# Image tokens, retention attention and routed experts on one core: the PSUM banks split three and five, the expert biases loaded later, the last tiles chosen in the last turn, and new order tables

### Which function is being tuned?

```python
h = patches @ W.T + b                     # 64 images, 196 patches of 768 values, to D = 192
h = concat([cls, h], 1) + pos_embed       # 197 rows per image
h = concat([h, txt], 1)                   # T = 229 rows per image

x = layernorm(h)                          # attention: H = 6 heads, DQK = 128, DV = 64
Q, K = xpos(x @ Wq, +1), xpos(x @ Wk, -1)
scores = einsum('bihd,bjhd->bhij', Q, K) * DQK ** -0.5 * decay_mask(T)
o = groupnorm(einsum('bhij,bjhv->bihv', scores, x @ Wv))     # per image and head
h = h + (o * silu(x @ Wg)) @ Wo

x = layernorm(h)                          # experts: E = 8 of inner size 96, each token takes 2
w, idx = gate(x)                          # softmax, the best 2 of 4 groups, then the best 2 experts
def expert(x, W1, B1, W3, B3, W2, B2):
    return swiglu((x @ W1 + B1) * (x @ W3 + B3)) @ W2 + B2
h = h + sum_k w_k * expert_k(x) + shared_expert(x)
```

### What does the change do?

- `psA` has three banks and `psF` five. Projections go round three banks; `mix`, `head_sums` and the second half of the turned tokens use bank 2 of `psA`. In `psF` `g_turn` writes bank 3 and `down` has bank 4 for itself, so that `down` waits for the reader of the `down` before it, and `x_in` and `turn_2` no longer wait for a `down`.
- The biases of the first expert layer were loaded by 36 DMAs into `qk` ahead of the later pieces of weights. They now come by 6 DMAs after all other constants, into tensors that nothing uses yet, are rounded by ScalarE ahead of `gate_tanh.0` of the first turn, and their low part is taken by VectorE ahead of `gate_mul.2` of that turn. Row 0 of `w_2`, one of those places, is loaded after that.
- The choice of the flush's tiles (`pick.27` to `pick.43`) is made in the last turn's own steps, and no longer after all turns. The fills no longer wait for the scatters; the first fetch of the flush does.
- The flush works off 27 tiles, still in 14 groups (28 entries are chosen).
- The five order tables are new.

The diff; lines that only follow from a new bank number or name are mostly left out.

```diff
 
 TILES = 7
-FLUSH_TILES = 28
+FLUSH_TILES = 27
+FLUSH_SLOTS = 28
 XROUND = 4
 GROUPS = 6
...
     if name in EMBEDDING:
         return p < PAIRS - 1
-    if name == "pick" and at[0] >= PICKS_ALL and p == LAST:
-        return False
     if name in EXPERTS or (name in BY_GROUP and at[0] in SHARED_GROUPS):
...
 TENSOR = in_order("""
-    project.0  project.1  turn_2.late  project.2  project.3  low_2.late  project.4  project.5  up.0  project.6
-    project.7  up.1  project.8  project.9  project.10  project.11  project.12  project.13  score.0.0  g_turn.0
-    score.0.1  score.1.0  x_in.0  score.1.1  project.14  x_low.0  score.2.0  project.15  up.2  mix.0.0  g_turn.1
-    score.2.1  mix.0.1  down.0  up.3  score.3.0  score.3.1  mix.1.0  down.1  g_turn.2  score.4.0  mix.1.1  pos
-    score.4.1  score.5.0  down.2  score.5.1  gate_in.0  g_turn.3  mix.2.0  mix.2.1  x_in.1  gate_in.1  head_sums
-    x_low.1  gate_in.2  up.4  embed.0  embed.1  g_turn.4  up.5  attn_out.0  attn_out.1  down.3  turn_1  down.4
-    g_turn.5  low_1  down.5
+    project.0  project.1  project.2  project.3  turn_2.late  project.4  low_2.late  project.5  project.6  project.7
+    up.0  project.8  project.9  project.10  up.1  project.11  project.12  project.13  project.14  g_turn.0  project.15
+    x_in.0  score.0.0  score.0.1  down.0  x_low.0  score.1.0  score.1.1  up.2  score.2.0  mix.0.0  mix.0.1  score.2.1
+    score.3.0  up.3  mix.1.0  score.3.1  score.4.0  mix.1.1  score.4.1  g_turn.1  pos  score.5.0  score.5.1  down.1
+    mix.2.0  g_turn.2  gate_in.0  mix.2.1  g_turn.3  down.2  x_in.1  gate_in.1  head_sums  x_low.1  gate_in.2  up.4
+    embed.0  embed.1  down.3  up.5  g_turn.4  down.4  attn_out.0  attn_out.1  turn_1  g_turn.5  low_1  down.5
 """)
 
 
 SCALAR = in_order("""
-    lo_1.late  norm_2.late  change.0  scaled.5.late  change.1  hi_2.late  change.2  change.3  lo_2.late  change.4
-    change.5  half.0  logits.0  change.6  change.7  logits.1  half.1  change.8  change.9  tanh.0  exp  value.0
-    value.1  change.10  g_copy.0  change.11  x_hi.0  x_lo.0  tanh.1  value.2  value.3  half.2  g_copy.1  retained.0
-    half.3  tanh.2  g_copy.2  retained.1  tanh.3  scaled.2  copy  g_copy.3  retained.2  x_hi.1  x_lo.1  half.4
-    scale_a.0  gate_tanh.0  gate_tanh.1  scale_b.0  scale_b.1  scale_a.1  tanh.4  scale_b.2  scale_a.2  gate_tanh.2
-    g_copy.4  half.5  norm_1  tanh.5  scaled.3  hi_1  scaled.4  g_copy.5
+    change.0  change.1  norm_2.late  change.2  change.3  hi_2.late  change.4  change.5  lo_2.late  change.6  change.7
+    half.0  logits.0  change.8  change.9  scaled.5.late  half.1  change.10  logits.1  change.11  tanh.0  value.0
+    value.1  g_copy.0  value.2  exp  value.3  x_hi.0  x_lo.0  half.2  tanh.1  retained.0  half.3  tanh.2  retained.1
+    g_copy.1  tanh.3  g_copy.2  g_copy.3  retained.2  x_hi.1  x_lo.1  gate_tanh.0  gate_tanh.1  gate_tanh.2  half.4
+    scaled.2  copy  scale_a.0  scale_b.0  scale_b.1  tanh.4  scale_a.1  scale_b.2  scale_a.2  scaled.3  g_copy.4
+    scaled.4  half.5  norm_1  tanh.5  hi_1  g_copy.5  lo_1
 """)
 
 
@@ -196,26 +194,27 @@
 TINY = -float(2.0 ** -126)
 ONE_BITS = 0x3F800000
 VECTOR = in_order("""
-    pick.38.late  pick.39.late  pick.40.late  pick.41.late  pick.42.late  cos.0  sin.0  cos.1  sin.1  pick.43.late
-    cos.2  sin.2  cos.3  sin.3  cos.4  pick.0  cos.5  prod.0  sin.4  clip_e.0  sin.5  clip_o.0  cos.6  pick.1  cos.7
-    sin.6  sin.7  lin.0  pick.2  cos.8  prod.1  cos.9  pick.3  glu.0  sin.8  sin.9  masked.0.0  pick.4  cos.10
-    masked.0.1  pick.5  clip_o.1  cos.11  masked.1.0  pick.6  clip_e.1  pick.7  sin.10  pick.8  lin.1  pick.9
-    masked.1.1  pick.11  fate.0  pick.12  glu.1  pick.13  sin.11  pick.14  pick.15  prod.2  pick.17  clip_o.2
-    clip_e.2  finish.0  masked.2.0  masked.2.1  lin.2  pick.18  masked.3.0  glu.2  pick.19  prod.3  masked.3.1
-    clip_e.3  finish.1  masked.4.0  pick.20  clip_o.3  pick.21  masked.4.1  lin.3  pick.22  pick.23  masked.5.0
-    pick.24  pick.25  glu.3  pick.26  masked.5.1  variance.0  variance.1  pick.27  pick.28  variance.2  factors.0
-    fate.1  factors.1  factors.2  prod.4  pick.29  clip_o.4  gate_mul.0  clip_e.4  lin.4  glu.4  tokens.0  gate_mul.1
-    pick.30  pick.31  gate_mul.2  pick.32  tokens.1  stats_1  prod.5  pick.33  add_attn.0  pick.34  clip_e.5  pick.35
-    add_attn.1  clip_o.5  pick.36  lin.5  stats_2  glu.5  pick.37
+    pick.32.late  add_attn.1.late  stats_2.late  cos.0  pick.33.late  cos.1  sin.0  sin.1  pick.34.late  cos.2  sin.2
+    cos.3  sin.3  cos.4  sin.4  cos.5  sin.5  cos.6  cos.7  sin.6  pick.35.late  sin.7  pick.36.late  pick.37.late
+    prod.0  pick.38.late  cos.8  cos.9  pick.39.late  sin.8  clip_o.0  sin.9  clip_e.0  pick.40.late  cos.10  lin.0
+    cos.11  pick.41.late  pick.42.late  glu.0  pick.43.late  pick.0  prod.1  pick.1  pick.2  pick.3  clip_o.1  pick.4
+    clip_e.1  fate.0  masked.0.0  pick.5  masked.0.1  pick.6  sin.10  pick.7  lin.1  pick.8  pick.9  pick.11  pick.12
+    masked.1.0  pick.13  finish.0  masked.1.1  prod.2  pick.14  masked.2.0  pick.15  clip_e.2  masked.2.1  clip_o.2
+    lin.2  pick.17  masked.3.0  sin.11  glu.1  pick.18  masked.3.1  glu.2  masked.4.0  pick.19  prod.3  masked.4.1
+    clip_o.3  pick.20  clip_e.3  masked.5.0  lin.3  masked.5.1  pick.21  glu.3  pick.22  pick.23  finish.1  pick.24
+    pick.25  pick.26  variance.0  pick.27  variance.1  pick.28  pick.29  pick.30  variance.2  prod.4  factors.0
+    gate_mul.0  factors.1  gate_mul.1  factors.2  tokens.0  clip_e.4  clip_o.4  lin.4  gate_mul.2  fate.1  glu.4
+    tokens.1  stats_1  add_attn.0  pick.31  prod.5  clip_e.5  clip_o.5  lin.5  glu.5
 """)
 
 GPSIMD = in_order("""
-    rstd_2.late  add.3.late  by_sin.0  by_sin.1  by_sin.2  by_sin.3  add.4.late  by_sin.4  by_sin.5  add.5.late
-    by_sin.6  by_sin.7  by_sin.8  by_sin.9  add.6.late  by_sin.10  by_sin.11  scatter.0  scatter.1  add.0  scatter.2
-    gn_rstd  add.1  scatter.3  scatter.4  gated.0  gated.1  gated.2  scatter.5  scatter.6  rstd_1  scatter.7  add.2
+    add.2.late  scatter.7.late  add.3.late  rstd_2.late  by_sin.0  by_sin.1  add.4.late  by_sin.2  by_sin.3
+    add.5.late  by_sin.4  by_sin.5  by_sin.6  by_sin.7  by_sin.8  by_sin.9  by_sin.10  add.6.late  by_sin.11
+    scatter.0  scatter.1  scatter.2  scatter.3  scatter.4  scatter.5  gn_rstd  add.0  scatter.6  add.1  gated.0
+    gated.1  gated.2  rstd_1
 """)
 SYNC = in_order("""
-    fetch.0  fetch.1  fetch.2  fetch.3  load  store.0  fetch.4  store.1  fetch.5  fetch.6  text
+    fetch.0  fetch.1  load  fetch.2  fetch.3  fetch.4  fetch.5  fetch.6  store.0  store.1  text
 """)
 
...
 LAST_SHARED = [step[1] for step in TENSOR if step[0] == "up" and step[1] in SHARED_GROUPS][-1]
 GROUP_ORDER = [step[1] for step in TENSOR if step[0] == "up"]
 TURNED = [step for step in TENSOR
-          if step[0] in ("x_in", "g_turn", "pos", "turn_2") or step in (("embed", 0), ("attn_out", 0))]
-DOWNED = [step for step in TENSOR
-          if step[0] in ("x_in", "down", "turn_2") or step in (("embed", 1), ("attn_out", 1))]
-
-FLUSH_GROUPS = FLUSH_TILES // 2
-FLUSH_ROUNDS = FLUSH_TILES // XROUND
+          if step[0] in ("x_in", "pos", "turn_2") or step in (("embed", 0), ("attn_out", 0))]
+COPIED = [step for step in TENSOR
+          if step[0] in ("x_in", "g_turn", "turn_2") or step in (("embed", 1), ("attn_out", 1))]
+
+FLUSH_GROUPS = (FLUSH_TILES + 1) // 2
+FLUSH_ROUNDS = FLUSH_SLOTS // XROUND
 
 
...
-FLUSH_DOWNED = [step for step in FLUSH_TENSOR if step[0] in ("x_in", "down")]
+FLUSH_TURNED = [step for step in FLUSH_TENSOR if step[0] == "x_in"]
+FLUSH_COPIED = [step for step in FLUSH_TENSOR if step[0] in ("x_in", "g_turn")]
 
 
...
 
         slots = nc.dram_tensor("slots", (SLOT_ROWS, ROW), F32).ap()
         out_rows = a["out"].rearrange("i t d -> (i t) d")
-        psA = ctx.enter_context(nc.psum_tensor("psA", [P, 4, 512], F32))
-        psF = ctx.enter_context(nc.psum_tensor("psF", [P, 4, 512], F32))
+        psA = ctx.enter_context(nc.psum_tensor("psA", [P, 3, 512], F32))
+        psF = ctx.enter_context(nc.psum_tensor("psF", [P, 5, 512], F32))
 
 
...
         LN_OPS = 2 * CH + 1
         GN_OPS = 6
         X1_HI = 4
-        TOK_CONSTS, ATTN_CONSTS, FFN_CONSTS = 6, 5, 11
+        TOK_CONSTS, ATTN_CONSTS, FFN_CONSTS = 6, 5, 12
         SET_ZERO = 4
         SET_TOK = 8
-        SET_ATTN = 11
-        SET_ALL = 18
+        SET_ATTN = 10
+        SET_BIAS = 17
+        SET_ALL = 24
         ROWS_PICK, ELEMENT_PICK = 39, 34
 
-        bias_f = qk_flat[:, 0:FFC]
-        BIASES = [k * I + (E if k else 0) for k in range(4 * NE)]
-        strict_f = xt[:, XROUND - 1, 0:P]
-
-        J0 = FLUSH_TILES
+        strict_f = hb_flat[:, PIECE:PIECE + P]
+        bias_at = [(w_2[0:1, :], 0, 2 * NE), (xt[:, :, :].rearrange("p a b -> p (a b)")[0:1, :], 18, 8),
+                   (gT[:, :, :].rearrange("p a b -> p (a b)")[0:1, :], 26, 5),
+                   (trial[:, :, :].rearrange("p a b -> p (a b)")[0:1, :], 31, 2), (cmp[0:1, :], 33, 2),
```

(122 more changed lines are left out.)

44 lines of the change are left out of this document (20 added, 24 removed).

### What does the profiler show before the change?

The page is one execution under the profiler, slowest core; times in us unless marked ns, Lnnn a source line. Parts: engine busy times, 40 slices in busy tenths (PEclk is TensorE's granted clock), DMA queues, the critical chain, the costliest instruction groups (busy, mean ns, idle before and its releaser), DMA issues. The chain is left out here.

```text
span 2612.8 us, 50884 instructions
## 1 busy us (share of the span) xinstructions
PE 2240.2 (86%) x12896; PEld 1958.1 (75%) x12896; DVE 1580.7 (60%) x4994; ACT 1589.0 (61%) x3899; POOL 1312.1 (50%) x1155
## 2 busy tenths in 40 slices
PE   2789998989999899898999989989999989887554
PEld 1678787878888788787888778878888878776343
DVE  3556676666676666666666666666667667664221
ACT  3446666666666666666666766666666666664232
POOL 0344556655555555655555555655555554663233
PEclk7999999999999999999999999999999999997685
DMA  5301222222212222222212222222222222222222
GB/s 140 110 28 49 55 53 51 58 57 57 49 39 56 53 53 51 55 57 57 57 33 55 56 51 49 55 59 57 56 44 46 54 54 51 49 40 41 59 46 29
DMA packets 162217, 141.64 MB, mean 54 GB/s; under 512 B 20756, under 2 KB 155349, under 8 KB 162166
## 3 DMA queue, kind: packets, MB, share of 16 engines
q1 hardware_dynamic: 114310, 89.95, 12.8%
q0 software_dynamic: 47856, 51.08, 11.4%
HBM read 78.66 MB, written 66.01 MB: 55 GB/s over the span
## 5 line engine op out<-in xcount | busy, mean ns | idle before, releaser
L797 POOL TENSOR_TENSOR swap<-swap,rot_tab 128x458 f32<-128x458 f32 x384 | 452.0, 1219 | 225.0 <-ACT swap L921 218.5
L830 POOL DMA_INDIRECT slots<-x2row,index x254 | 251.9, 992 | 601.6 <-DVE heads L1379 472.5
L841 POOL DMA_INDIRECT out<-hb,tile_id x217 | 358.5, 1652 | 230.4 <-ACT hb L1049 98.5
L1166 DVE TENSOR_TENSOR qk<-psA,rot_tab 128x458 f32<-128x458 f32 x384 | 242.7, 632 | 214.4 <-ACT swap L921 207.6
L1173 DVE TENSOR_TENSOR qk<-qk,swap 128x458 f32<-128x458 f32 x384 | 275.9, 732 | 63.2 <-POOL swap L797 61.8
L920 ACT ACTIVATE swap<-psA 64x458 f32<-64x458 f32 x384 | 211.6, 551 | 127.7 <-DVE qk L1173 102.6
L1517 PE MATMUL psF<-w_tok,patch 128*128 128x192 f32 (+1 forms) x1536 | 257.0, 328 | 2.6 <-DMA patch<-in_patches 2.6
L1712 PE MATMUL psF<-w,gT 97*128 (+1 forms) x746 | 182.5, 366 | 86.4 <-ACT gT L1042 52.7
L1517 PEld LDWEIGHTS psF<-w_tok,patch 128*128 128x128 f32 (+1 forms) x1536 | 252.0, 178 | 3.0 <-DMA patch<-in_patches 2.9
L1481 PE MATMUL psA<-x1A_hi,wA_hi 128*128 128x458 f32 x480 | 198.6, 414 | 42.1 <-DMA w_o<-in_w_o 31.3
L1028 ACT ACTIVATE hb<-psF 128x384 f32<-128x384 f32 x202 | 94.3, 467 | 229.8 <-PE psF L1505 182.3
(11 more groups left out here) (241 smaller groups left out, 5970.6 us busy)
## 6 DMA issues: line engine op xcount, KB each, us to landing
patch<-in_patches SPq DMA_DIRECT2D x32, 1176.0 KB, 6.5
xt<-slots SPq DMA_DIRECT2D x245, 100.5 KB, 2.4
out<-hid SPq DMA_DIRECT2D x64, 96.0 KB
out<-hid SPq DMA_DIRECT2D x64, 75.8 KB
slots<-x2row,index POOLq DMA_INDIRECT x254, 2.6
slots<-in_c_fill SPq DMA_DIRECT2D x36, 100.5 KB, 2.5
out<-hb,tile_id POOLq DMA_INDIRECT x217, 3.6
hid<-in_txt SPq DMA_DIRECT2D x64, 24.0 KB
```

Of the source, the lines that this page charges most:

```text
L797: nc.gpsimd.tensor_tensor(s, s, rot_tab[:, k:k + 1, :].to_broadcast([P, 2, T]), ALU.mult).then_inc(s_sin, 1)
L830: nc.gpsimd.indirect_dma_start(slots, bass.IndirectOffsetOnAxis(ap=index[:, slot, c:c + 1], axis=0), x2row[:, c, :], None).then_inc(s_scat ...
L841: nc.gpsimd.indirect_dma_start(out_rows, bass.IndirectOffsetOnAxis(ap=tokens_of[:, j:j + 1], axis=0), hb[:, buffer_of(p, g), j % 2, :], No ...
L1166: nc.vector.tensor_tensor(qk[:, n, :].rearrange("p (b t) -> p b t", b=2), psA[:, n % 4, 0:TT].rearrange("p (b t) -> p b t", b=2), rot_tab[ ...
```

### How fast was the old version?

| | |
|---|---|
| timed runs, median of 3 | 2616.57 us (2610.71 to 2617.12) |
| profiled execution, its own time | 2614.95 us |
| its span in the trace | 2612.8 us |
| granted TensorE clock, mean | 0.949 of full speed |
| TensorE busy (matmuls) | 2240.2 us, 86% |
| VectorE busy | 1580.7 us, 60% |
| ScalarE busy | 1589.0 us, 61% |
| GpSimd busy | 1312.1 us, 50% |
| TensorE busy in 0 to 65 us / 65 to 130 us | 14.49 us / 50.55 us |
| TensorE busy in 2220 to 2293 us | 65.51 us |
| TensorE busy in 2480 to 2540 us / 2540 to 2613 us | 37.05 us / 34.29 us |

### What happened to the run time?

Run time went up by 10.4%.

| | before | changed |
|---|---|---|
| timed runs, median | 2613.72 us (2610.71 to 2617.12, 4 runs) | 2885.05 us (2881.09 to 2893.65, 4 runs) |
| span of the profiled execution | 2612.8 us | 2891.8 us |
| granted TensorE clock, mean | 0.949 | 0.918 |

The change makes the kernel slower: ratio 1.1042, 95% interval 1.1021 to 1.1063, or 271 us.

The account below looks back on a forecast made before the run. TensorE was taken as the limit in the turns, the bias DMAs' queue as delaying the loading, and the adds as the flush's limit; 18 + 11 + 15.5, about 45 us off 2616.6, gave 2572 us, range 2530 to 2608.

Parts of the forecast that it names:

- a net gain of 0.6 us a turn: Turns: waits removed by the fifth bank, less new waits from three attention banks, net 18 us over 30 turns.
- two waits of TensorE: Turns: `down` on VectorE's shared-expert finish, 0.85 us a turn, and `turn_2` on ScalarE's scaled `down`, 0.71, go.
- The counter-case: Turns: three banks and `mix`'s single bank add 1.5 us stalls each, 46 against 26 us: 2637 us; slower 0.07.
- The loading: Start: 36 bias DMAs delay the first projection; some 17 us go, about 6 come back, net 11 us.
- The flush: End: an earlier first fetch saves 11 us and one tile less 4.5 us, together 15.5 us.
- The tile less: Flush: adds follow each other at 4.5 us a tile and are the limit, so one tile less saves 4.5 us.
- The early choice: Flush: with fills already under way, the first fetch goes near 2452 instead of 2463.3, 11 us earlier.

Follow-up runs that it names:

- the changes at the two ends alone: Kernel before, old banks and tables, with only biases loaded last, flush tiles chosen in the last turn, fills without the scatter wait, 27 flush tiles: 2602.35 us.

### Why was the prediction wrong?

The prediction was 2572 us, 45 us less; measured are 2885 us, 271 us more. By the runs the way there goes so: the changes at the two ends alone take the kernel from 2615 to 2602 us. Three banks for attention and five for the experts, with the old order of the work but for what three banks demand, take it to 2885.5 us. The new order tables, where VectorE's loop lies well, bring it to 2797.4 us, 88 us back. The place of VectorE's loop in the changed program then loses as much again, 88 us, and the sum is 2885 us.

**The main cause is the three banks for attention.** The prediction named the wait of a projection for the copies of the one three before it. It took 1.56 us a turn of old waits to vanish and a net gain of 0.6 us a turn, 18 us in all, and so put all new waits at about 1 us a turn, without a row for them. That step failed. With the old order on the new banks, and the values copied late, TensorE waits in 17 turns for 87.7 us on `cos`, the last reader of a bank, 5.2 us a turn; the kernel before waits there for 7.6 us in 19 turns. The loss against the run of the ends alone is 283 us, or 283 / 31 = 9.1 us a turn. In the two traces it is 160 us more in which TensorE is idle, 5.2 us a turn, and 125 us more in which it is busy with the same work, 4.0 us a turn. With the old order the longer waits are all on the attention's banks: from 800 to 2200 us TensorE's waits on `psA` come to 107.5 us in 17 turns against 21.4 us in 19, and those on `psF`, the experts' banks, to 78.2 us against 96.2. So the split of the experts' banks is not what lost the time there. With the best order that was run on the new banks (new tables, early fetches, no fetch of instructions) 135 us are left, 4.4 us a turn. The tables can thus hide about half of it. They do so by moving the waits: in the changed kernel those on `psA` are 12.6 us in 17 turns, less than before, and those on `psF` 178.6 us, 61.4 of them for `add_attn.1` and 27.3 for fetched tiles. That the price of the new tables is the price of three banks is argued and not shown, since the new tables were not run on the old banks. How much a still better order would hide was not tried, and neither was a kernel with three banks for attention and the experts' banks as they were, which would give the cost of the three banks by themselves.

**The waits that were to vanish had only moved.** The prediction credited the fifth bank with two waits of TensorE, 0.85 us a turn of `down` for the finish of the shared expert, and 0.71 us of `turn_2` for the scaled `down`. The first was misread: the step that `down` waits for there is `add_attn.1`, VectorE's addition of the attention's output, which shared bank 3 with `down`. In the new plan `g_turn.5` follows in that bank and waits for the same step, 0.86 us a turn where no fetch of instructions stands in front of it, and 3.6 us in the changed kernel. The second did vanish, but a wait that goes is a gain only if the next one does not end as late: `turn_2` waits for the normalised rows instead, 17.1 us in 17 turns. Neither brought the gain that the sum took.

**The counter-case was of the right kind and too small.** It had the three banks adding 1.5 us of stalls to each turn, for 2637 us. A turn measured 83.1 us against 72.2 in the traces. The term was mis-sized, and a hole in TensorE's work costs twice: in the turn shown, the stretch of the projections is idle for 7.2 us instead of 2.3, and in the stretch behind it the granted clock is 0.94 where it was 1.00. With the old order on the new banks a matmul of the same line and shape takes 0.33 us ahead of a wait of 2.08 us for `cos` and 0.52 us behind it. Over the span TensorE is busy for 2374.7 us instead of 2240.2. The clock is not all of that: with the fetches made early the mean clock is 0.948, as before, and TensorE is still busy for 2305.5 us. Where these 65 us lie was not followed up.

**The fetch of instructions was not foreseen at all.** At each of 26 returns of the loop VectorE stands still for 3.0 us in the mean, 79.0 us in all, and 5 packets of instructions are loaded. With 25 idle waits ahead of the loop the packets fall from 158 to 28 and the time by 88 us, with nothing else changed. The place decides whether the fetch comes: the loop of 473 instructions has it where it begins at 1150, 1406 and 1662, each 256 behind the last, and not where it begins at 1167, 1175, 1180 and 1278. The tables decide what it costs: in the kernel before, moved to 1406, VectorE pauses for 110 us, its wait for ScalarE in `cos` shrinks by 107.9 us, and the time is not longer. The new table has `add_attn.1` right behind the return, and `g_turn.5`, which took over the bank of `attn_out.1`, waits for it for 3.6 us a turn, and for 0.9 us without the fetch. The Trainium skill, page "Runtime: NRT & Kernel Launch", section "Instruction fetch mechanics", says that instructions come in blocks of 256 and that a taken branch out of the two blocks at hand waits for its target to be loaded. The period of 256 agrees. By the second half of that sentence the loop would wait wherever its 473 instructions lie in three blocks, and they fit into two from only 40 places in 256. The places without the fetch reach from 1167 to 1278, 111 apart, so some of them would have to wait too, and the runs show no fetch there. The measurement decides; what makes a place free of the fetch stays open.

**The loading was right in kind.** The forecast was a first projection 17 us earlier and 6 us given back. With the ends alone the wait for the output weights falls from 31.3 to 12.6 us and the first projection comes 19.2 us earlier, at 51.7 us. But 11.7 us are given back in the first turn: the second turn begins at 124.3 us instead of 131.8, 7.5 us earlier against 11 forecast. The term that was too small is what is given back.

**The flush was half wrong.** The tile less saves its add, 4.3 us at the rate of the adds. The early choice was to bring 11 us and brought under 1. The first fetch of the flush went 16 us earlier, at 2447.2 us, but the first add of the flush followed the last add of the last turn by 19.5 us, against 20.3 before. VectorE's first step of the flush, `fate`, waits for that last add to land. All its later steps stand behind it, and so does the fetch of the next four tiles, for which TensorE waits ahead of its first `down`. From `fate` to the first add are 15.8 us, against 16.7 before. The step that failed took the first fetch for what the flush begins with; the last add of the turns already held it, and the prediction had used the chain of adds only for the rest of the flush.

**A test of the order that failed.** `add_attn.1` and `stats_2` moved back ahead of the last group's end made the kernel slower, 2842.6 against 2797.4 us, since they wait for the attention's output and hold up the group. With the choice of tiles finished early and the load of the patches behind the fetches it took 2737.3 us: in the new tables, 60 us were lost by a fetch held behind small steps and behind a transfer of 1.2 MB. How the 60 us divide between the two was not measured.

### What carries over to other kernels?

Count what a buffer does before it is given away: a wait of 0.4 us a turn on the readers of four banks says that the fourth bank is just enough, not that three will do nearly as well, and a hole in TensorE's work was paid for a second time by its clock. Look up the line that a wait names before giving it a cause: in this kernel the wait for the reader of a bank went to the step that was put into that bank next. In a kernel with a loop, compare the packets of the instruction queue and look for pauses put down to "issue" at the loop's first step; a few idle instructions ahead of the loop can take them away, and steps that others wait for should not stand first in it. Before a gain at the start of a stage is booked, ask which of the conditions of its first result comes last.

### What did the runs show of the hardware that was not expected?

- The fetch at the return of a loop: a standstill of 3.0 us in the mean (79.0 us in 26) in the changed kernel and of 2.6 us (68.7 in 26) in the kernel before with its loop at 1406, with 5 packets each, there with a second pause of 1.6 us (41.7 in 26) further on, and a dependence on the loop's place with a period of 256 instructions.
- A small step of VectorE can last until a GpSimd step beside it ends. In the changed kernel `pick.41`, 8 elements, takes 160 ns at the least and 2080 ns at the median; in the kernel before, where it stands ahead of the `by_sin` steps, it takes 166 to 169 ns in all 32 cases. VectorE's and GpSimd's timelines beside it:

```profile
1463.49 2.08 DVE L1316 TENSOR_TENSOR heads<-heads 128x8 f32<-128x8 f32 x1
```

```profile
1463.90 1.64 POOL L805 TENSOR_TENSOR swap<-swap,rot_tab 128x458 f32<-128x458 f32 x1
```

Both end within 0.03 us of each other (1465.57 and 1465.54). With the picks among the `by_sin` steps VectorE is busy for 82 us more over the span than before (1662.6 against 1580.7 us), and with the old tables on the new banks for 1588 to 1592 us. What that costs was not measured by itself. The Trainium skill, page "SBUF — State Buffer", section "Who interferes with whom", calls the port pair that VectorE and GpSimd share an exclusive lock, held for a whole instruction; these rows agree with that, though GpSimd's step begins the later of the two in the profile.
